# One graph network layer with all its down chunks in rounded passes, and two steps moved on VectorE and GpSimd

## The chip, the cores and the metric

The kernel runs on 1 core of one Trainium2 chip, as one launch. The metric is the device time of that core in microseconds (us), the median of several executions. In the rows PE is TensorE, DVE is VectorE, ACT is ScalarE, POOL is GpSimd and SP is SyncE, which here only issues DMAs.

## What is computed

Four blocks follow each other on x of shape (32, 256, 256), each added to x after a layer norm: a masked attention, an LSTM over the 256 steps, a graph network of three layers, and a product with an FP8 weight. The change touches the third block alone:

```python
x = node_features                       # 32 graphs, N = 256 nodes, D = 256
for l in range(3):
    si = x @ attn_w[l, :d]
    sj = x @ attn_w[l, d:]
    scores = si[:, :, None] + sj[:, None, :] + attn_b[l]
    scores = jnp.where(scores >= 0, scores, 0.2 * scores)
    attn = softmax(jnp.where(mask, scores, -inf), axis=-1)
    agg = jnp.einsum('bij,bjd->bid', attn, x)
    h = layernorm(x + agg, g1[l], beta1[l])
    ff = gelu(h @ W1[l] + b1[l]) @ W2[l] + b2[l]     # 256 -> 1024 -> 256
    x = layernorm(h + ff, g2[l], beta2[l])
```

## The kernel before

`gnn_phase` (L840) holds all nodes in SBUF (`t.nodes`) and walks over 3 layers of 32 graphs. The text calls the layers first, second and last (l = 0, 1, 2). Every engine has its own list of steps, written out by hand in a `body` per graph: graphs 0 to 2 and 28 to 31 of a layer are unrolled, graphs 3 to 27 run in a loop with the graph's number in a register (`walk`, L953). Semaphores alone tie the engines together, so each engine does its steps strictly in the order of its `body`. In one body the graph "now" goes through the two big products, while the graph "ahead" goes through attention and its first norm, "soon" gets its scores, and "behind" its second norm.

TensorE, per body (L1678): `scores` of soon; `up` of the hidden chunks 0 and 1; `turn_probs` of ahead (four transposes); `up` of 2 and 3; `aggregate` of ahead (L1598); in the first layer `down` of chunks 0 and 1; `up` of 4 to 7; some of the `down` chunks; `turn_h` of ahead (L1607); the other `down` chunks. A hidden bank is two chunks of 128 of the 1024 hidden features, so there are 4 banks, with the numbers 0 to 3. `up` splits each product into three rounded passes (L1633): upper part by upper part, rest by upper, upper by rest, with float32r operands. `down` (L1639 to L1666) does the same for banks 1 to 3, but in the first layer takes bank 0 as one full float32 product of the raw operands:

```python
FIRST = (1, 0, 0)
products = ((act_upper, w2_upper), (act_rest, w2_upper), (act_upper, w2_rest))   # q >= FIRST[l]
products = ((act_raw, w2_raw),)                                                   # q < FIRST[l]
```

Each bank that is split needs an upper part (a ScalarE copy, L1191, for the banks in `ON_ACT[l]`, which are 1, 2, 3 in the first layer; else a VectorE cast, L1399) and a rest (VectorE subtraction, L1401, in `split_act`).

VectorE, per body (L1496): `feed` and `stats2_of` of behind (L1415, L1422), `turned` of ahead (L1339: the transposed probabilities from PSUM to `probsT`, L1343), `moments2`, in later layers `split_act` of bank 0, `largest` of soon (L1326, and the sign turn L1331), `reciprocals` (L1337), `aggregated` of ahead (L1345: residual L1353, statistics L1359, L1363), `split_act` of bank 1, `pair_entered` (L1435: products with the score weights, of which only the sums are used), `as_neighbour` (L1308: L1316, L1317, L1319), the banks 2 and 3, the moments of a graph that enters or leaves, `split_hT` (L1370), `next_pair`.

ScalarE, per body in the first layer: slope of the scores, gelu (L1186) of banks 0 and 1, `norm2`, norm of an entering graph, gelu of bank 2, `norm1` of ahead (L1202), gelu of bank 3 with its upper part, `hT_out` (L1239), the exponentials of soon. In the later layers `norm1` comes after the gelu of bank 3.

GpSimd, per body: `residual` (L1068), `rsqrt2` (four tiny steps, L1041 to L1046, of which L1044 is the power), then either `enter` (first layer, L1101: the block input of graph b + 4 is added) or `leave` (last layer, L1108: the block output of graph b - 2 is added), `residual_end` (L1076), `rsqrt1`, `scale` and `move` (L1085, L1092), `rsqrt_extra`.

The tile `aw_first` (score weights of the first layer) lies over the first quarter of `act_upper`, which is free as long as bank 0 of the first layer is not split. The unused products of `pairs` go to two scratch tiles, `product[0]` and `product[1]`.

Ahead of the walk each engine has a `start`. TensorE (L1669): scores and transposes of graph 0, `aggregate(0)`, scores of graph 1, `shift_bias(0)` (L1617, 32 tiny products with the first weight), `turn_h(0)`. VectorE (L1469): ... `turned(0)`, `pair_entered(1)`, `as_neighbour(1)`, first half of `split_w1`, `aggregated(0)`, `pair_entered(2)`, `largest(1)`, and so on.

Of the kernel before, what the change touches and what calls it, by code (L numbers as in the profile page):

```python
# [15 lines left out]
P = 128  # L16
B, N, D = 32, 256, 256
NT = N // P
# [3 lines left out]
L = 3  # L22
FF = 4 * D
MC = FF // P
# [815 lines left out]
def gnn_phase(nc, t, a, hidden, masks, aside):  # L840
# [5 lines left out]
    with ExitStack() as ctx:  # L846
# [39 lines left out]
        probs, probsT = sb("probs", [P, NT, N]), sb("probsT", [P, NT, N])  # L886
        total, rtotal = tiny(NT), tiny(NT)
        r1, h, r2 = (sb(n, [P, NT, D]) for n in ("r1", "h", "r2"))
        product = [sb(f"product{s}", [P, NT, D]) for s in range(2)]
        act_at = nc.sbuf_base  # L890
        act_rest, act_upper = sb("act_rest", [P, MC, N], F32R), sb("act_upper", [P, MC, N], F32R)
        act_raw = over("act_raw", [P, MC, N], act_at)

        aw_first = over("aw_first", [P, NT, D], act_at + 4 * MC * N)
        lent = t.x[:, B - LENT:B, :, :]

        def w1_of(l):
# [34 lines left out]
        upper_by_act, upper_by_dve, act_done = (sem(n) for n in ("upper_by_act", "upper_by_dve", "act_done"))  # L932

        ON_ACT = ((1, 2, 3), (1, 3), (3,))
        FIRST = (1, 0, 0)

        def before(l, per_graph):

# [6 lines left out]
            return banks(l) - len(ON_ACT[l])  # L945

        def banks(l):
            return NB - FIRST[l]

        def w2_part(l, half):  # L950
            return slice(max(half * MC // 2, 2 * FIRST[l]), (half + 1) * MC // 2)

        def walk(eng, start, body, end):  # L953

# [22 lines left out]
        with nc.Block() as block:  # L977
# [59 lines left out]
            def _(pool):  # L1037
# [80 lines left out]
                def body(later, soon, ahead, now, behind, past):  # L1118
                    e, gone = entering(now), leaving(past)
                    residual(*now)  # L1120
                    if behind:
                        rsqrt2(*behind)
                    if e is not None:
                        enter(e)
                    if gone is not None:
                        leave(gone)
                    residual_end(*now)
                    if ahead:
                        rsqrt1(*ahead)
                    if behind:  # L1130
                        scale(*behind)
                        move(*behind)
                    if e is not None:
                        rsqrt_extra(e)
                    if gone is not None:
                        rsqrt_extra(B + gone)
# [13 lines left out]
            def _(act):  # L1150
# [77 lines left out]

                def w2_uppers(l, half):
                    act.wait_ge((w2_half_in, net_in)[half], (l + 1) * 16)  # L1230
                    part = w2_part(l, half)
                    act.activation(w2_upper[:, part, :], w2_raw[:, part, :], ACT.Copy).then_inc(w2_upper_done, 1)

                def hT_out(l, b):
# [72 lines left out]
            def _(dve):  # L1307
# [31 lines left out]
                def turned(l, b):  # L1339
                    n = l * B + b  # L1340
                    dve.wait_ge(turned_ps, n + 1)
                    after(dve, agg_ps, n)
                    dve.tensor_copy(probsT[:, :, :], turn_bank[:, :]).then_inc(turned_done, 1)  # L1343

                def aggregated(l, b):  # L1345
# [36 lines left out]
                def split_w2(l, half):  # L1382

                    dve.wait_ge(w2_upper_done, 2 * l + half + 1)
                    part = w2_part(l, half)
                    dve.tensor_tensor(w2_rest[:, part, :], w2_raw[:, part, :], w2_upper[:, part, :].bitcast(F32),
                                      ALU.subtract).then_inc(w2_done, 1)

                def split_act(l, b, part):

                    n = l * B + b
                    for q in part:
                        span = slice(2 * q, 2 * q + 2)
                        on_act = sum(k < q for k in ON_ACT[l])
                        if q in ON_ACT[l]:
                            dve.wait_ge(upper_by_act, before(l, act_uppers) + b * act_uppers(l) + on_act + 1)
                        else:
                            dve.wait_ge(gelu_done, n * NB + q + 1)
                            dve.tensor_copy(act_upper[:, span, :], act_raw[:, span, :]).then_inc(upper_by_dve, 1)  # L1399
                            dve.wait_ge(upper_by_dve, before(l, dve_uppers) + b * dve_uppers(l) + q - FIRST[l] - on_act + 1)  # L1400
                        dve.tensor_tensor(act_rest[:, span, :], act_raw[:, span, :], act_upper[:, span, :].bitcast(F32),  # L1401
                                          ALU.subtract).then_inc(act_done, 1)

# [65 lines left out]
                def start(later, soon, at):  # L1469
# [8 lines left out]
                    reciprocals(*at)  # L1478
                    moments_extra(2, 2)
                    turned(*at)  # L1480
                    pair_entered(1, 0)
                    pair_entered(1, 1)
                    as_neighbour(*soon)
                    split_w1(0, 0)
                    aggregated(*at)
                    pair_entered(2, 0)
                    pair_entered(2, 1)
                    largest(*soon)
# [7 lines left out]
                def body(later, soon, ahead, now, behind, past):  # L1496
# [9 lines left out]
                        turned(*ahead)  # L1506
                    if behind:
                        moments2(*behind)
                    if FIRST[l] == 0:
                        split_act(l, b, range(0, 1))  # L1510
                    if soon:
                        largest(*soon)
                    if ahead:
                        reciprocals(*ahead)
                        aggregated(*ahead)
                    split_act(l, b, range(1, 2))
                    entered = later and later[0] == 0
# [46 lines left out]
            def _(pe):  # L1564
# [74 lines left out]
                def down(l, b, chunks):  # L1639
# [3 lines left out]
                        after(pe, r2_done, n)  # L1643
                    for m in chunks:
                        first = isinstance(b, int) and b == 0
                        q = m // 2
                        if q >= FIRST[l]:
                            if m % 2 == 0:
                                pe.wait_ge(act_done, before(l, banks) + b * banks(l) + q - FIRST[l] + 1)
                            if first and q in (FIRST[l], NB // 2):  # L1650
                                pe.wait_ge(w2_done, 2 * l + q // (NB // 2) + 1)
                            products = ((act_upper, w2_upper), (act_rest, w2_upper), (act_upper, w2_rest))
                        else:
                            if m % 2 == 0:
                                pe.wait_ge(gelu_done, n * NB + q + 1)
                            if first and m == 0:
                                pe.wait_ge(w2_half_in, 16)
                            products = ((act_raw, w2_raw),)
                        for it in range(NT):
                            for k, (x, w) in enumerate(products):  # L1660
                                last = pe.matmul(ff_bank[:, it * D:(it + 1) * D], x[:, m, it * P:(it + 1) * P], w[:, m, :],  # L1661
# [14 lines left out]
                    turn_h(*at)  # L1676

                def body(later, soon, ahead, now, behind, past):  # L1678
                    early = 2 * FIRST[now[0]]
                    if soon:  # L1680
                        scores(*soon)
                    up(*now, range(0, 2))
                    if ahead:
                        turn_probs(*ahead)
                    up(*now, range(2, 4))
                    if ahead:
                        aggregate(*ahead)
                    if early:
                        down(*now, range(0, early))
                    up(*now, range(4, MC))  # L1690
                    turning = 4 if early and ahead and ahead[0] == now[0] else 6
                    down(*now, range(early, turning))
                    if ahead:
                        turn_h(*ahead)
                    down(*now, range(turning, MC))
                    if ahead and now[0] < ahead[0]:
                        shift_bias(ahead[0])
# [247 lines left out]
```

## Time and profile before

| | us |
|---|---|
| runs before, median of 3 (lowest to highest) | 2859.43 (2858.97 to 2859.89) |
| the profiled execution | 2855.47 |
| its span, first to last instruction | 2853.70 |
| PE busy over the span | 2599.3 (91%) |
| DVE / ACT / POOL busy | 2051.7 / 1923.1 / 1620.8 |
| mean granted TensorE clock | 0.987 of full |

The span is read in stretches: the graph network takes from about 1244 us to about 2766 us, the first layer up to about 1777 us, the second to about 2257 us, the last to the end. Matmuls are pipelined: the duration of one in a row is its latency, and the distance from one start to the next is what it costs.

### The profile page before, as it was taken

How to read it: one execution, taken by the hardware profiler on the slowest of the kernel's cores; microseconds unless marked ns; L12 is line 12 of the kernel's file. 1: busy time of each engine (PE TensorE's matmuls, PEld its weight loads, DVE VectorE, ACT ScalarE, POOL GpSimd, SP SyncE). 2: the span in 40 equal slices, each digit the busy share in tenths (PEclk: the TensorE clock that was granted, in tenths of full speed). 3: DMA queues.
4: the chain of work that ended last, by engine and by line, in shares of the span. 5: the costliest groups of instructions: out<-in, count | busy, mean ns of one | idle time of the engine just before them, and what ended most of it. 6: DMA issues, size and time to landing. Idle time of an engine off the chain costs nothing. (4 is left out here: it accounts for less than half of the span.)

```text
span 2853.7 us, 118072 instructions
## 1 busy us (share of the span) xinstructions
PE 2599.3 (91%) x44224; PEld 2380.4 (83%) x44224; DVE 2051.7 (72%) x6871; ACT 1923.1 (67%) x5044; POOL 1620.8 (57%) x2677
## 2 busy tenths in 40 slices
PE   7999999978888888869999999999999999999956
PEld 5777777767777777759999999999999999999955
DVE  7999899834444444447777777777777888888868
ACT  4667666734444444448888887778787778888734
POOL 6777777600000000027888885666666677777755
PEclk9999999999999999979999999999999999999989
DMA  3111111000000000020000011100000100000003
GB/s 93 45 37 37 37 37 46 14 11 13 13 13 13 13 13 12 12 79 27 28 24 26 28 35 44 33 7 9 9 9 10 33 28 9 7 9 9 8 8 110
DMA packets 110838, 74.60 MB, mean 26 GB/s; under 512 B 51504, under 2 KB 109360, under 8 KB 110512
## 3 DMA queue, kind: packets, MB, share of 16 engines
q1 hardware_dynamic: 96800, 61.03, 7.4%
q10 hardware_dynamic: 13968, 12.72, 1.6%
q8 instruction: 34, 0.56, 0.1%
q14 instruction: 36, 0.29, 0.0%
HBM read 51.68 MB, written 22.02 MB: 26 GB/s over the span
## 5 line engine op out<-in xcount | busy, mean ns | idle before, releaser
L1633 PE MATMUL g_H<-g_hT_upper,g_w_upper 128*128 128x256 f32 x1536 | 461.3, 300 | 0.2
L1633 PE MATMUL g_H<-g_hT_upper,g_w_rest 128*128 128x256 f32 x1536 | 434.9, 283 | 0.0
L1633 PE MATMUL g_H<-g_hT_rest,g_w_upper 128*128 128x256 f32 x1536 | 434.6, 283 | 0.0
L1661 PE MATMUL g_F<-g_w_upper,g_act_upper 128*128 128x256 f32 x1408 | 410.2, 291 | 8.1 <-DVE g_act_rest L1401 5.0
L1186 ACT ACTIVATE g_act_raw<-g_H,g_small 128x256 f32<-128x256 f32 x768 | 318.9, 470 | 125.1 <-PE g_H L1633 123.9
L758 POOL COPY l_xt<-seq 128x64 f32 x256 | 60.5, 236 | 599.8 <-PE l_O L769 596.1
L1661 PE MATMUL g_F<-g_w_upper,g_act_rest 128*128 128x256 f32 x1408 | 395.7, 281 | 0.0
L1661 PE MATMUL g_F<-g_w_rest,g_act_upper 128*128 128x256 f32 x1408 | 395.3, 281 | 0.0
L330 ACT ACTIVATE a_probs<-a_S,a_nmax 128x256 f32<-128x256 f32 x512 | 236.6, 481 | 107.2 <-DVE a_nmax L428 84.5
L797 ACT ACTIVATE l_ic<-l_G 128x128 f32<-128x128 f32 x256 | 71.1, 278 | 342.2 <-PE l_G L769 342.2
L1401 DVE TENSOR_TENSOR g_act_rest<-g_act_raw,g_act_upper 128x512 fp32r<-128x512 f32 x352 | 268.2, 763 | 45.8 <-ACT g_act_upper L1191 40.2
L1633 PEld LDWEIGHTS g_H<-g_hT_upper,g_w_upper 128*128 128x128 f32 x1536 | 293.9, 191 | 4.1 <-DVE g_hT_rest L1370 1.2
L1633 PEld LDWEIGHTS g_H<-g_hT_rest,g_w_upper 128*128 128x128 f32 x1536 | 294.3, 192 | 2.5
L1633 PEld LDWEIGHTS g_H<-g_hT_upper,g_w_rest 128*128 128x128 f32 x1536 | 293.8, 191 | 0.0
L1661 PEld LDWEIGHTS g_F<-g_w_upper,g_act_upper 128*128 128x128 f32 x1408 | 265.7, 189 | 22.5 <-DVE g_act_rest L1401 22.1
L1661 PEld LDWEIGHTS g_F<-g_w_upper,g_act_rest 128*128 128x128 f32 x1408 | 265.4, 189 | 0.0
L1661 PEld LDWEIGHTS g_F<-g_w_rest,g_act_upper 128*128 128x128 f32 x1408 | 265.1, 188 | 0.0
L769 PE MATMUL l_G<-wh,l_hT 128*32 128x128 f32 x4096 | 165.6, 279 | 106.6 <-DVE l_hT L831 106.0
L816 DVE SCALAR_TENSOR_TENSOR l_fresh<-l_ic 128x64 f32<-128x64 f32 x256 | 57.6, 225 | 278.1 <-ACT l_ic L797 278.1
L1044 POOL TENSOR_TENSOR g_small<-g_small,eps_power 128x2 f32<-128x2 f32 x256 | 218.3, 853 | 20.0
L428 DVE CUSTOM_DVE_ANT_0 a_S<-a_S,a_mask 128x256 f32<-128x256 f32 x512 | 200.3, 461 | 30.7 <-PE a_S L610 25.7
L769 PEld LDWEIGHTS l_G<-wh,l_hT 128*32 128x32 f32 x4096 | 96.6, 109 | 147.9 <-DVE l_hT L831 147.7
(223 smaller groups left out, 8161.8 us busy)
## 6 DMA issues: line engine op xcount, KB each, us to landing
gmask<-masks ACTq DMA_DIRECT2D x97, 128.0 KB, 2.0
x<-in_x_dram SPq DMA_DIRECT2D x32, 256.0 KB, 3.1
a_adj<-in_adj_dram SPq DMA_DIRECT2D x32, 256.0 KB, 2.8
hidden<-l_hs SPq DMA_DIRECT2D x512, 16.0 KB, 1.4
seq<-hidden SPq DMA_DIRECT2D x32, 256.0 KB, 2.7
out_dram<-q_res SPq DMA_DIRECT2D x32, 256.0 KB, 2.1
masks<-gmask SPq DMA_DIRECT2D x32, 128.0 KB, 1.7
g_w_raw<-in_L_gnn_W_dram SPq DMA_DIRECT2D x6, 512.0 KB, 3.9
```

What stands on the lines that cost most here:

```text
L330: last = act.activation(probs[h % PROBS][:, it, :], score_bank[h % HG][:, it * N:(it + 1) * N], ACT.Exp, scale=-1.0, bias=nmax[:, h, it:it ...
L428: last = dve.tensor_tensor_reduce(out=score_bank[h % HG][:, part], in0=score_bank[h % HG][:, part], in1=mask[i][:, part], scale=1.0, scala ...
L758: pool.tensor_copy(xt[i][:, :, :], t.seq[:, :, s * 2 + i, :]).then_inc(xt_done, 1)
L769: last = pe.matmul(bank[j * B:(j + 1) * B, 0:(gates.stop - gates.start) * HQ], x[:, c, :], w[:, c, gates, j * HQ:(j + 1) * HQ], start=Fals ...
L797: act.activation(ic[:, :, :], ic_bank[u % 2][:, 0:2 * HQ], ACT.Tanh).then_inc(ic_done, 1)
L816: dve.scalar_tensor_tensor(out=fresh[:, :], in0=ic[:, 0, :], scalar=1.0, in1=ic[:, 1, :], op0=ALU.add, op1=ALU.mult)
L1044: pool.tensor_tensor(rstd[:, :, 0], veps[:, :, 0], t.power[:, :], ALU.pow).then_inc(rstd_done, 1)
L1186: last = act.activation(act_raw[:, 2 * q + i, :], hidden_bank[q][:, i * N:(i + 1) * N], ACT.Gelu, bias=b1_shifted[:, 2 * q + i:2 * q + i + 1])
L1401: dve.tensor_tensor(act_rest[:, span, :], act_raw[:, span, :], act_upper[:, span, :].bitcast(F32), ALU.subtract).then_inc(act_done, 1)
L1633: last = pe.matmul(hidden_bank[m // 2][:, m % 2 * N:(m % 2 + 1) * N], w[:, c, m * P:(m + 1) * P], x[:, c, :], start=(c == 0 and k == 0), s ...
L1661: last = pe.matmul(ff_bank[:, it * D:(it + 1) * D], x[:, m, it * P:(it + 1) * P], w[:, m, :], start=(m == 0 and it == 0 and k == 0), stop= ...
```

## The change

In the first layer bank 0 of `down` is taken in three rounded passes too, after all of `up`, with its upper part and rest made by VectorE between `reciprocals` and `aggregated`. `aw_first` gets a tile of its own, in place of `product[1]`, and the unused products of the second score weight go into `probsT`; so `turned` waits for the sums that wrote there before, and in `start` `aggregated(0)` comes before `pair_entered(1)`. In the last layer `leave` stands before `rsqrt2` on GpSimd.

```diff
-        product = [sb(f"product{s}", [P, NT, D]) for s in range(2)]
+        product, aw_first = (sb("product", [P, NT, D]), probsT), sb("aw_first", [P, NT, D])
-        aw_first = over("aw_first", [P, NT, D], act_at + 4 * MC * N)
-        FIRST = (1, 0, 0)
...
                 def body(later, soon, ahead, now, behind, past):        # GpSimd
                     e, gone = entering(now), leaving(past)
                     residual(*now)
+                    if gone is not None:
+                        leave(gone)
                     if behind:
                         rsqrt2(*behind)
                     if e is not None:
                         enter(e)
-                    if gone is not None:
-                        leave(gone)
                     residual_end(*now)
...
                     dve.wait_ge(turned_ps, n + 1)                       # VectorE, turned
                     after(dve, agg_ps, n)
+                    if l == 0:
+                        dve.wait_ge(extra_done, min(b + 2, B) if isinstance(b, int) and b > 0 else 1 if isinstance(b, int) else b + 2)
+                    if l < L - 1 or isinstance(b, int) and b < 4:
+                        after(dve, pair_done, 2 * (n - 3))
                     dve.tensor_copy(probsT[:, :, :], turn_bank[:, :]).then_inc(turned_done, 1)
...
                     turned(*at)                                         # VectorE, start
+                    split_w1(0, 0)
+                    aggregated(*at)
                     pair_entered(1, 0)
                     pair_entered(1, 1)
                     as_neighbour(*soon)
-                    split_w1(0, 0)
-                    aggregated(*at)
...
-                    if FIRST[l] == 0:                                   # VectorE, body
+                    if l > 0:
                         split_act(l, b, range(0, 1))
                     if soon:
                         largest(*soon)
                     if ahead:
                         reciprocals(*ahead)
+                    if l == 0:
+                        split_act(l, b, range(0, 1))
+                    if ahead:
                         aggregated(*ahead)
                     split_act(l, b, range(1, 2))
...
                     if ahead:                                           # TensorE, body
                         aggregate(*ahead)
-                    if early:
-                        down(*now, range(0, early))
                     up(*now, range(4, MC))
-                    turning = 4 if early and ahead and ahead[0] == now[0] else 6
-                    down(*now, range(early, turning))
+                    turning = 4 if now[0] == 0 and ahead[0] == 0 else 6
+                    down(*now, range(0, turning))
                     if ahead:
                         turn_h(*ahead)
                     down(*now, range(turning, MC))
```

The rest of the diff follows from FIRST being gone: counts of banks, the halves of the second weight (its first half is now split whole in `start`), and `down` with one kind of product.

## Rows read from the trace of the kernel before

**Rows 1.** Line L1571, once per graph, in loops of layers: count, ns, first and last start.

```profile
L1571 PE MATMUL g_S<-gmask,identb x19: 390/390/390, 1430.6 to 1707.5; 128*128 128x512 bf16 x19
...
L1571 PE MATMUL g_S<-gmask,identb x21: 390/390/390, 1851.2 to 2145.3; 128*128 128x512 bf16 x21
...
L1571 PE MATMUL g_S<-gmask,identb x21: 390/390/390, 2333.0 to 2631.9; 128*128 128x512 bf16 x21
```

**Rows 2.** Timeline of TensorE, first layer: start, us, line, out<-in, count.

```profile
1559.42 1.89 PE L1661 MATMUL g_F<-g_w_raw,g_act_raw 128*128 128x256 f32 x8
...
1567.05 0.28 PE L1661 MATMUL g_F<-g_w_upper,g_act_rest 128*128 128x256 f32 x1
...
1567.17 0.28 PE L1661 MATMUL g_F<-g_w_rest,g_act_upper 128*128 128x256 f32 x1
...
1567.56 0.39 PE L1661 MATMUL g_F<-g_w_upper,g_act_upper 128*128 128x256 f32 x1
```

**Rows 3.** Timeline of VectorE in the same graph, [idle before and its releaser].

```profile
1559.73 0.88 DVE L1353 SCALAR_TENSOR_TENSOR g_r<-g_A,g_small,seq 128x256 f32<-128x256 f32 x2 [1.41 <-PE g_A L1598]
...
1561.82 0.67 DVE L1401 TENSOR_TENSOR g_act_rest<-g_act_raw,g_act_upper 128x512 fp32r<-128x512 f32 x1
...
1566.67 0.83 DVE L1401 TENSOR_TENSOR g_act_rest<-g_act_raw,g_act_upper 128x512 fp32r<-128x512 f32 x1 [1.24 <-ACT g_act_upper L1191]
```

**Rows 4.** Timeline of GpSimd in the same graph.

```profile
1558.89 1.28 POOL L1101 TENSOR_TENSOR x<-x,seq  x1
...
1560.12 1.42 POOL L1076 TENSOR_TENSOR g_h<-g_h,g_beta_row 128x256 f32<-128x256 f32 x2
...
1561.98 0.57 POOL L1041 TENSOR_TENSOR g_small<-g_small,eps_power 128x2 f32<-128x2 f32 x1 [0.44 <-DVE g_small L1363]
...
1563.81 0.19 POOL L1046 TENSOR_TENSOR g_small<-g_small 128x2 f32<-128x2 f32 x1
```

**Rows 5.** Timeline of ScalarE in the same graph: norm1.

```profile
1564.18 1.08 ACT L1202 ACTIVATE g_r<-g_r,g_small 128x256 f32<-128x256 f32 x2
```

**Rows 6.** Timeline of VectorE and GpSimd in an unrolled graph of the second layer.

```profile
2209.85 0.69 DVE L1401 TENSOR_TENSOR g_act_rest<-g_act_raw,g_act_upper 128x512 fp32r<-128x512 f32 x1
2209.93 0.66 POOL L1046 TENSOR_TENSOR g_small<-g_small 128x2 f32<-128x2 f32 x1
```

**Rows 7.** Timeline of one graph of the last layer, several engines.

```profile
2484.02 1.43 POOL L1068 TENSOR_TENSOR g_h<-g_r,g_g_row 128x256 f32<-128x256 f32 x2 [0.20 <-issue]
...
2486.48 0.43 DVE L1399 CAST g_act_upper<-g_act_raw 128x512 fp32r<-128x512 f32 x1 [0.30 <-ACT g_act_raw L1186]
...
2487.75 1.29 POOL L1108 TENSOR_TENSOR x<-x,seq  x1
...
2489.35 0.88 DVE L1353 SCALAR_TENSOR_TENSOR g_r<-g_A,g_small,seq 128x256 f32<-128x256 f32 x2 [0.22 <-issue]
...
2492.63 0.39 PE L1661 MATMUL g_F<-g_w_upper,g_act_upper 128*128 128x256 f32 x1
```

**Rows 8.** Line L1331 in the first, then the last layer: ns min/median/max.

```profile
L1331 DVE TENSOR_SCALAR g_small<-g_small x31: 169/169/171, 1296.2 to 1758.2; 128x2 f32<-128x2 f32 x31
...
L1331 DVE TENSOR_SCALAR g_small<-g_small x25: 609/704/711, 2294.2 to 2652.8; 128x2 f32<-128x2 f32 x25
```

**Rows 9.** Timeline of the start: VectorE, then TensorE.

```profile
1268.51 0.87 DVE L1353 SCALAR_TENSOR_TENSOR g_r<-g_A,g_small,seq 128x256 f32<-128x256 f32 x2
...
1273.05 0.16 DVE L1319 TENSOR_TENSOR g_parts<-pair,g_parts 128x2 fp32r<-128x2 f32 x1
...
1268.86 4.21 PE L1617 MATMUL g_T<-g_small,g_act_raw 128*128 128x1 f32 x32
1273.69 1.12 PE L1607 MATMUL g_A<-ident,g_r 128*128 128x128 f32 x4 [0.62 <-ACT g_r L1202]
```

**Rows 10.** Windows of the start: stretch, us, PE busy, granted clock, DMA share, GB/s.

```profile
1268.40:1271.70 3.30, 3.30 (x32) 1.00 0.14 40
1271.80:1278.40 6.60, 5.85 (x26) 0.50 0.06 20
```

More of the change, by code:

```diff
@@ L947, in banks, with w2_part @@
         def banks(l):
-            return NB - FIRST[l]
-        def w2_part(l, half):
-            return slice(max(half * MC // 2, 2 * FIRST[l]), (half + 1) * MC // 2)
+            return NB
+        def w2_part(half):
+            return slice(half * MC // 2, (half + 1) * MC // 2)
         def walk(eng, start, body, end):
@@ L1230, in w2_uppers @@
                     act.wait_ge((w2_half_in, net_in)[half], (l + 1) * 16)
-                    part = w2_part(l, half)
+                    part = w2_part(half)
                     act.activation(w2_upper[:, part, :], w2_raw[:, part, :], ACT.Copy).then_inc(w2_upper_done, 1)
@@ L1384, in split_w2 @@
                     dve.wait_ge(w2_upper_done, 2 * l + half + 1)
-                    part = w2_part(l, half)
+                    part = w2_part(half)
                     dve.tensor_tensor(w2_rest[:, part, :], w2_raw[:, part, :], w2_upper[:, part, :].bitcast(F32),
@@ L1399, in split_act @@
                             dve.tensor_copy(act_upper[:, span, :], act_raw[:, span, :]).then_inc(upper_by_dve, 1)
-                            dve.wait_ge(upper_by_dve, before(l, dve_uppers) + b * dve_uppers(l) + q - FIRST[l] - on_act + 1)
+                            dve.wait_ge(upper_by_dve, before(l, dve_uppers) + b * dve_uppers(l) + q - on_act + 1)
                         dve.tensor_tensor(act_rest[:, span, :], act_raw[:, span, :], act_upper[:, span, :].bitcast(F32),
@@ L1645, in down @@
                         first = isinstance(b, int) and b == 0
[L1646 to L1658, printed above, removed]
+                        if m % 2 == 0:
+                            pe.wait_ge(act_done, n * NB + m // 2 + 1)
+                        if first and m % (MC // 2) == 0:
+                            pe.wait_ge(w2_done, 2 * l + m // (MC // 2) + 1)
+                        products = ((act_upper, w2_upper), (act_rest, w2_upper), (act_upper, w2_rest))
                         for it in range(NT):
@@ L1678, in body @@
                 def body(later, soon, ahead, now, behind, past):
-                    early = 2 * FIRST[now[0]]
                     if soon:
```

## The prediction, made before the changed kernel was built or run

> **What bounds the kernel now.** I read the page's busy shares first (the table of times: TensorE 91%), then the line that runs once per graph, in the loop of each layer, because it gives the time of one graph: (1707.5 - 1430.6) / 18 = 15.38 us in the first layer, 294.1 / 20 = 14.71 in the second, 298.9 / 20 = 14.95 in the last [rows 1]. Then the timelines of one graph, engine by engine. The second layer already does on TensorE what the first will do after the change: all eight down chunks in three passes. Its 14.71 is therefore TensorE's own floor for a graph of the changed first layer, 0.67 below today's.
>
> Where are those 0.67? The full product of bank 0 is eight records in 1.89 us, latency of the last included; twelve rounded passes at 0.12 from start to start are 1.44. That is 0.3 to 0.45, and I take 0.3, as the latency of the last record is hidden [rows 2]. The rest is a stall: the matmul at 1567.56 starts 0.39 after the one before, where 0.12 is usual, and its own 0.39 instead of 0.28 is the mark of a restart, 0.27 + 0.11 = 0.38 [rows 2]. 0.3 + 0.38 is 0.68, and the two layers agree.
>
> The stall is the end of a chain that begins at `aggregate` and not at a bank of `up`. VectorE waits 1.41 us for `aggregate` and starts `aggregated` at 1559.73 [rows 3]; GpSimd's `rsqrt1` runs from 1561.98 to 1564.00 [rows 4]; ScalarE's `norm1` starts at 1564.18 [rows 5] and the gelu of bank 3 stands behind it; VectorE waits 1.24 us for that bank's upper part and subtracts from 1566.67 to 1567.50 [rows 3]; TensorE goes on at 1567.56 [rows 2]. A shorter TensorE list alone only makes this stall longer. What counts is whether the change moves the chain.
>
> **The change, part by part.**
>
> *TensorE, first layer:* -0.3 us a graph of work, all of it turned into waiting while the chain stands. So 0 by itself; -0.67 if the chain gets that much shorter.
>
> *Bank 0 on VectorE.* It adds a cast of 0.43 [rows 7] and a subtraction of 0.69 [rows 6], some 1.15 together with the step between them. They stand in the 1.41 in which VectorE waits for `aggregate`, from 1558.32 on. The added waits of `turned` have no row. The nearest are the 0.20 and 0.22 us that the profile puts down to issue [rows 7]; the bounds are 0 and 0.3, I take 0.2. `turned` itself has cover, and 1558.32 + 0.2 + 0.1 + 1.15 = 1559.77 against 1559.73 for `aggregated`: nothing is lost on VectorE. If that cover were gone, each 0.1 would cost 0.1 a graph.
>
> *What these two do to GpSimd* is the larger point. Today the last step of `rsqrt2` takes some 0.2 like its twin at 1563.81 and is done at about 1558.86, and `enter` follows at 1558.89 [rows 4]. Where that step was issued 0.08 after such a subtraction, it took 0.66 and ended with it [rows 6]. The new pair of instructions makes this the usual case: the step ends with bank 0's subtraction, near 1559.70, and `enter` and `residual_end` behind it end near 1562.35 where they end at 1561.54 today [rows 4]. Then bank 1's subtraction, due at 1561.82 [rows 3], meets a wide GpSimd operation and waits for it: it ends near 1562.9, not at 1562.49. `rsqrt1` is behind that again: its first step ends today at 1562.55, 0.06 after that subtraction [rows 3, 4]. So `rsqrt1` is 0.4 later. `norm1` gets 0.13 back, since today it starts 0.17 after `rsqrt1` for ScalarE is still busy with bank 2, and bank 2 now comes 1.4 us earlier [rows 4, 5]. The last subtraction of the chain meets GpSimd's wide steps too (0.83 against 0.67 [rows 3]), and these are 0.4 late. Between 0.27 and 0.4 I take **+0.33 a graph**; the lower bound is -0.13 (nothing in GpSimd's way), the upper 0.43. It holds for the graphs that have an `enter`, 1 to 27: 27 x 0.33 = **+8.9 us**, bounds -3.5 and +11.6. The DMAs that follow `enter` are issued 0.8 later and are needed a graph later: 0.
>
> *The start.* `aggregated(0)` now precedes `pair_entered(1)` and `as_neighbour(1)`. The scores of graph 1 wait for the latter, and on TensorE they stand ahead of `shift_bias(0)` and `turn_h(0)`. `aggregated(0)` itself gains 0.1 at most (1268.4), as it needs `aggregate`, done just after 1268.2. From its start to the end of the last step of an `as_neighbour` are 4.7 us today (1268.51 to 1273.21 [rows 9]), with a `largest` of 0.9 between that will not be there: the scores can start at 1268.4 + 3.8 = 1272.2 and `shift_bias` at 1273.3, not at 1268.86. Today that step takes 4.21, 2.84 of it up to 1271.70 at the full clock and 1.37 at half [rows 9, 10]. As it stands it would end at 1277.5; all at half the clock it is 2 x 2.84 + 1.37 = 7.05 and ends at 1280.4. `turn_h` is at 1273.69 today [rows 9]: +3.8 or +6.7. The granted clock fell to 0.50 after a stretch of idle time and tiny products [rows 10], and there is more of that now; I take **+6.5 us**, bounds 3.8 and 7. ScalarE's `norm1(0)` behind the scores of graph 1 ends by 1275.2 and is covered by `shift_bias`. Splitting the first half of the second weight whole (0.6 more on VectorE, 0.4 on ScalarE) lies in waits of over 1 us there: 0.
>
> *Last layer.* `leave` today runs from 2487.75 to 2489.04 [rows 7], and the sign turn L1331 falls into it: 0.70 in all the loop's graphs, 0.17 in the first layer [rows 8]. That holds up `aggregated` (2489.35) and so the subtraction of bank 1, for which TensorE waits at 2492.63 [rows 7]: 14.95 - 14.71 = 0.24 a graph [rows 1]. After the change `leave` follows `residual` at once, 2485.45 to 2486.74 [rows 7]. There it delays the cast of bank 0, due at 2486.48, by 0.1 (at most 0.26), and L1331 is out of its way: -0.53 + 0.1 = -0.43 for `aggregated`, more than the 0.24 that TensorE can use. Behind `leave` are `rsqrt2` and `residual_end`, some 0.8 later; `norm2` waits for them and the gelu of bank 2 behind it, whose cast on VectorE comes over a microsecond later: covered. **-0.24 x 28 = -6.7 us.** The other bound: L1331 now meets `residual_end`, as late as ever or 0.25 later: 0 to +7.
>
> *Second layer and crossings:* one more wait in `turned`, 0.1 us, on a VectorE that waits for TensorE: 0. The crossing into the second layer: 1 us either way.
>
> Sum: 6.5 + 8.9 - 6.7 = **+8.7 us**. Against the profiled execution's 2855.47 (span 2853.70) this is 2864.2; that execution lies 4.0 below the median of the runs, so for the median 2859.43 + 8.7 = **2868.1**, rounded to 2868.
>
> The step on which the sign hangs is who holds up whom between VectorE and GpSimd. In the rows a subtraction with both inputs in SBUF held up a tiny GpSimd step for its whole length [rows 6], and a GpSimd addition held up a tiny VectorE one [rows 8]. The Trainium skill (SBUF — State Buffer, Who interferes with whom) states that such instructions exclude each other whole, and that the order of issue decides. By that rule L1331, issued shortly before `residual_end`, goes free and the last layer's term is the -6.7 of the sum; by the row alone, in which all 25 graphs are held up, it would be 0, and the sum 2875. The trace agrees with the rule as far as these rows go.
>
> **The rivals.**
>
> 1. *The first layer reaches TensorE's floor* (faster). Place: `rsqrt1` and bank 1's subtraction. If the first step of `rsqrt1` is issued ahead of that subtraction, it is not held up: today this costs it 0.57 - 0.2 = 0.37 [rows 4] and as much again in the next steps, and with 0.13 on ScalarE the chain shortens by over 0.67. Then 27 x -0.67 = -18.1, and 6.5 - 18.1 - 6.7 = -18.3: 2841. For it: the second layer runs at 14.71 with the same work [rows 1]. Against: the subtraction is issued first today [rows 3, 4], and GpSimd only gets later. Chance 0.12.
> 2. *GpSimd is not held up far enough to matter:* -3.5 in the first layer, total -3.7, 2856. It needs `enter` to begin by about 1559.2. Chance 0.15.
> 3. *`leave` in its new place gains nothing or does harm:* 0 to +7 instead of -6.7, total +15.4 to +22: 2875 to 2882. This is also the case that the move does not do what it says. It decides within 0.1 us, between L1331 and `residual_end`. Chance 0.18.
> 4. *The later `turned` knocks the second layer off its floor*, as L1331 meets `residual_end` there: 0.53 a graph [rows 8] in 25 graphs, +13, total +22: 2881. Chance 0.10.
>
> **How the numbers follow.** The forecast has 0.45, with a range of its own of 2860 to 2873. A difference of 0.2% (5.7 us) is about what a measurement of this kernel can tell from none. Faster by more than that (below 2853.7): rival 1 and a little of rival 2, 0.15. Within it (up to 2865.1): most of rival 2 and the lower part of the forecast, 0.28. Slower: the rest, 0.57. The range reaches from rival 2 to rivals 3 and 4, leaving out rival 1 and the far side of rival 4: 2852 to 2882.
>
> **What would show it.** In the changed profile: `turn_h(0)` in the start 4 to 7 us later; the first layer's graphs at 15.5 to 15.8 us, the last subtraction still ending just ahead of TensorE's restart, L1046 of `rsqrt2` at 0.6 and more; the second layer at 14.71; the last layer near 14.71 with L1331 at 0.17. Wrong if the first layer comes below 15.3, or if L1331 is still at 0.7 in the last.

## The result, and the profile of the changed kernel

The changed kernel takes **2867.41 us** (median of 7 runs, 2865.04 to 2871.37) where the kernel before, run beside it, takes 2859.43 (7 runs, 2857.17 to 2865.75). The ratio is 1.0026, its 95% interval 1.0016 to 1.0036: slower by 8.0 us, a little more than the 0.2% that a measurement of this kernel can tell from nothing. The profiled execution took 2867.76 us with a span of 2866.0. One of the twelve executions of experiment 4's kernel took 3236.83 us at a mean granted clock of 0.746, and its ratio leaves that one out.

The line that runs once per graph in this trace is the last residual, VectorE's `r2` (L1415 before, L1417 now); many records of the line used before the prediction are missing from it. First, by that line and in stretches inside the loops of layers 1, 2 and 3 (count, ns, first and last start):

```profile
L1417 DVE TENSOR_TENSOR g_r<-g_F,g_h x19: 684/685/693, 1410.4 to 1693.3; 128x512 f32<-128x512 f32 x19
...
L1417 DVE TENSOR_TENSOR g_r<-g_F,g_h x20: 684/686/689, 1865.6 to 2145.1; 128x512 f32<-128x512 f32 x20
...
L1417 DVE TENSOR_TENSOR g_r<-g_F,g_h x23: 691/692/693, 2347.2 to 2670.8; 128x512 f32<-128x512 f32 x23
```

A graph takes 282.9 / 18 = 15.72 us in the first layer, 279.5 / 19 = 14.71 in the second, 323.6 / 22 = 14.71 in the last; before it was 15.38, 14.71 and 14.95 [rows 1]. So the first layer lost some 0.33 (0.32 by the medians in experiment 3) and the last gained 0.24, as two steps of the prediction have it. The starts of the same line cut the whole span into sections, from the LSTM's end (the start of its last transpose, L831) to the end (us, worked out from the traces):

```
                    LSTM to    layer 1  between  layer 2  between  layer 3  last r2
                    first r2   32 r2             32 r2             32 r2    to the end
before                49.1      484.5     15.5    465.1     16.1    461.7    118.8
after                 56.7      491.9     14.6    466.2     16.5    456.0    121.8
after - before        +7.6       +7.5     -0.9     +1.0     +0.4     -5.7     +3.0
```

The last column is code that the change doesn't touch. In the ten single executions of this study it lies between 118.8 and 122.8 without order, and the profiled execution of before has the lowest: part of why that one lies 4.0 below its median. Without it, and with layer 1 and the crossing behind it taken together, the change costs 7.6 + 6.6 + 1.4 - 5.7 = 9.9 us in these two traces and 8.0 between the medians.

**The first layer.** One graph, timelines of VectorE, GpSimd, ScalarE and TensorE (start, us, line, out<-in, count, [idle before and its releaser]):

```profile
1569.28 0.69 DVE L1345 COPY g_probsT<-g_T 128x512 f32<-128x512 f32 x1
...
1571.41 0.69 DVE L1403 TENSOR_TENSOR g_act_rest<-g_act_raw,g_act_upper 128x512 fp32r<-128x512 f32 x1
1572.28 0.88 DVE L1355 SCALAR_TENSOR_TENSOR g_r<-g_A,g_small,seq 128x256 f32<-128x256 f32 x2 [0.17 <-PE g_A L1603]
...
1574.36 1.00 DVE L1403 TENSOR_TENSOR g_act_rest<-g_act_raw,g_act_upper 128x512 fp32r<-128x512 f32 x1
...
1579.41 0.95 DVE L1403 TENSOR_TENSOR g_act_rest<-g_act_raw,g_act_upper 128x512 fp32r<-128x512 f32 x1 [1.12 <-ACT g_act_upper L1189]
...
1571.50 0.66 POOL L1044 TENSOR_TENSOR g_small<-g_small 128x2 f32<-128x2 f32 x1
1572.12 1.29 POOL L1099 TENSOR_TENSOR x<-x,seq  x1
1573.38 1.43 POOL L1074 TENSOR_TENSOR g_h<-g_h,g_beta_row 128x256 f32<-128x256 f32 x2
1574.78 0.64 POOL L1039 TENSOR_TENSOR g_small<-g_small,eps_power 128x2 f32<-128x2 f32 x1
...
1576.90 1.09 ACT L1200 ACTIVATE g_r<-g_r,g_small 128x256 f32<-128x256 f32 x2 [1.24 <-POOL g_small L1044]
...
1579.84 0.28 PE L1658 MATMUL g_F<-g_w_rest,g_act_upper 128*128 128x256 f32 x1
1580.42 0.39 PE L1658 MATMUL g_F<-g_w_upper,g_act_upper 128*128 128x256 f32 x1 [0.30 <-DVE g_act_rest L1403]
```

Bank 0's subtraction (1571.41) holds the last step of `rsqrt2` for 0.66, `enter` (L1099) and `residual_end` (L1074) follow late and end at 1574.81. Bank 1's subtraction, due at 1574.36, meets them and takes 1.00 instead of 0.67 [rows 3]; `rsqrt1`'s first step ends 0.06 after it. TensorE still stands still ahead of its last two chunks, 0.58 from start to start where it was 0.39 [rows 2]. The same chain binds as before, and it is longer.

**The start** (TensorE's and VectorE's timeline, then windows: stretch, us, PE busy, granted clock, DMA share, GB/s):

```profile
1271.59 0.61 PE L1576 MATMUL g_S<-gmask,identb 128*128 128x512 bf16 x1 [4.43 <-DVE g_parts L1317]
...
1272.85 6.82 PE L1622 MATMUL g_T<-g_small,g_act_raw 128*128 128x1 f32 x32
1279.53 1.09 PE L1612 MATMUL g_A<-ident,g_r 128*128 128x128 f32 x4
...
1267.20 0.88 DVE L1355 SCALAR_TENSOR_TENSOR g_r<-g_A,g_small,seq 128x256 f32<-128x256 f32 x2 [2.23 <-PE g_A L1603]
...
1271.37 0.16 DVE L1317 TENSOR_TENSOR g_parts<-pair,g_parts 128x2 fp32r<-128x2 f32 x1
```

```profile
1271.80:1275.00 3.20, 3.20 (x16) 0.50 0.12 41
1275.00:1278.40 3.40, 3.40 (x17) 0.50 0.00 0
1278.40:1282.00 3.60, 3.50 (x14) 0.50 0.00 0
```

TensorE waits 4.43 us for `as_neighbour`; `shift_bias(0)` then takes 6.82, all of it at a granted clock of 0.50 (the 1.2 GHz level), where the first 2.84 us of it went at full clock before [rows 9, 10].

By `turn_h(0)` 6.4 of the 7.6 us are there (it starts 30.72 us after the LSTM's end before, 37.15 now). From it to the first `up` are 2.5 us in both kernels. The other 1.2 us come in graph 0 itself, from the first `up` (1276.21 before, 1282.04 now) to the first `r2`. Timelines of VectorE, then GpSimd, in the changed kernel:

```profile
1287.06 0.95 DVE L1401 CAST g_act_upper<-g_act_raw 128x512 fp32r<-128x512 f32 x1
1288.05 1.67 DVE L1403 TENSOR_TENSOR g_act_rest<-g_act_raw,g_act_upper 128x512 fp32r<-128x512 f32 x1
1289.64 0.87 DVE L1355 SCALAR_TENSOR_TENSOR g_r<-g_A,g_small,seq 128x256 f32<-128x256 f32 x2
...
1287.69 1.48 POOL L1099 TENSOR_TENSOR x<-x,seq 128x512 f32<-128x512 f32 x1
```

The new subtraction of bank 0 takes 1.67 beside `enter`, for 0.69 in the loop, and `aggregated` starts 7.60 after the first `up`, for 6.36 before.

**The last layer** (timelines of GpSimd and VectorE in one graph, then L1329, the sign turn that was L1331, in a stretch of that layer's loop):

```profile
2495.26 1.43 POOL L1066 TENSOR_TENSOR g_h<-g_r,g_g_row 128x256 f32<-128x256 f32 x2 [0.20 <-DVE g_r L1417]
2496.64 1.30 POOL L1106 TENSOR_TENSOR x<-x,seq  x1
...
2499.95 1.43 POOL L1074 TENSOR_TENSOR g_h<-g_h,g_beta_row 128x256 f32<-128x256 f32 x2
...
2498.02 0.43 DVE L1401 CAST g_act_upper<-g_act_raw 128x512 fp32r<-128x512 f32 x1 [0.29 <-ACT g_act_raw L1184]
...
2499.89 0.17 DVE L1329 TENSOR_SCALAR g_small<-g_small 128x2 f32<-128x2 f32 x1
2499.97 0.16 DVE L1335 RECIPROCAL g_small<-g_small 128x2 f32<-128x2 f32 x1
2500.35 0.88 DVE L1355 SCALAR_TENSOR_TENSOR g_r<-g_A,g_small,seq 128x256 f32<-128x256 f32 x2 [0.22 <-DVE g_small L1335]
```

```profile
L1329 DVE TENSOR_SCALAR g_small<-g_small x27: 169/170/757, 2309.1 to 2691.6; 128x2 f32<-128x2 f32 x27
```

`leave` (L1106) now ends at 2497.95, and the cast of bank 0 starts at 2498.02, not held up by it. The sign turn is issued 0.06 us ahead of `residual_end` and takes 0.17; its median in the layer is 0.170, against 0.704 before [rows 8].

### The profile page after: what moved, and what is told of

The parts are those of the page before. It is cut to its first block and busy times, and to the rows that moved or that the text cites. A ratio compares the mean times of both kernels' runs of the same rounds, so it can differ in the third digit from the quotient of the medians.

```text
span 2866.0 us, 118375 instructions
## 1 busy us (share of the span) xinstructions
PE 2595.1 (91%) x44257; PEld 2381.5 (83%) x44352; DVE 2084.6 (73%) x6935; ACT 1928.5 (67%) x5044; POOL 1669.9 (58%) x2677
## 5 line engine op out<-in xcount | busy, mean ns | idle before, releaser
L1658 PE MATMUL g_F<-g_w_upper,g_act_upper 128*128 128x256 f32 x1536 | 443.6, 289 | 13.4 <-DVE g_act_rest L1403 12.9
L1658 PE MATMUL g_F<-g_w_upper,g_act_rest 128*128 128x256 f32 x1536 | 431.7, 281 | 0.0
L1658 PE MATMUL g_F<-g_w_rest,g_act_upper 128*128 128x256 f32 x1536 | 431.0, 281 | 0.0
L1403 DVE TENSOR_TENSOR g_act_rest<-g_act_raw,g_act_upper 128x512 fp32r<-128x512 f32 x384 | 301.1, 784 | 44.5 <-ACT g_act_upper L1189 37.7
L1658 PEld LDWEIGHTS g_F<-g_w_upper,g_act_upper 128*128 128x128 f32 x1536 | 289.8, 189 | 23.1 <-DVE g_act_rest L1403 23.0
L1658 PEld LDWEIGHTS g_F<-g_w_upper,g_act_rest 128*128 128x128 f32 x1536 | 289.6, 189 | 0.0
L1658 PEld LDWEIGHTS g_F<-g_w_rest,g_act_upper 128*128 128x128 f32 x1536 | 289.3, 188 | 0.0
L1042 POOL TENSOR_TENSOR g_small<-g_small,eps_power 128x2 f32<-128x2 f32 x256 | 242.4, 947 | 20.0
```

The lines of the kernel that those rows point to most:

```text
L1042: pool.tensor_tensor(rstd[:, :, 0], veps[:, :, 0], t.power[:, :], ALU.pow).then_inc(rstd_done, 1)
```

## The experiments

**1. The two parts by themselves: the leaving sum alone, on the kernel before.**

```diff
                     residual(*now)
+                    if gone is not None:
+                        leave(gone)
                     if behind:
                         rsqrt2(*behind)
                     if e is not None:
                         enter(e)
-                    if gone is not None:
-                        leave(gone)
```

> The kernel before with leave moved ahead of rsqrt2, and nothing else. Theory (the sign turn L1331 escapes leave): the last layer's graphs go from 14.95 to 14.71 us, L1331 from 0.70 to 0.17 us, the other layers stay at 15.38 and 14.71; 28 graphs give -6 to -7 us, about 2853. Rival (the last layer's gain in the changed kernel comes from elsewhere, for example from bank counts or scratch tiles): 14.95 stays, no change in the total.

Measured: 2851.89 us (11 runs) against 2856.68 for before beside it, ratio 0.998 [0.9971, 0.9989]. The loops take 15.39, 14.71 and 14.71 us a graph, the last layer's section 455.9. It is the one part of the change that gains, 4.8 us between the medians, and this kernel is faster than both others.

**2. And the reverse: the changed kernel with the leaving sum back in its old place.**

```diff
                     residual(*now)
-                    if gone is not None:
-                        leave(gone)
                     if behind:
                         rsqrt2(*behind)
                     if e is not None:
                         enter(e)
+                    if gone is not None:
+                        leave(gone)
```

> The changed kernel with leave in its old place. Theory: the last layer is at 14.95 us again with L1331 at 0.70, +6 to +7 us against the changed kernel, about 2872; first layer 15.71 unchanged. Rival (the two parts of the change help each other): last layer other than 14.95.

Measured: 2873.66 us (4 runs), ratio 1.0049 [1.0033, 1.0064] to before (2860.63). The last layer is back at 14.96 a graph, the first stays at 15.70. The sign turn, in the last layer's loop, is held up again:

```profile
L1329 DVE TENSOR_SCALAR g_small<-g_small x27: 609/707/721, 2309.9 to 2699.3; 128x2 f32<-128x2 f32 x27
```

The parts don't touch each other: the move is worth 5.8 us of the last layer's section in the one kernel (461.7 to 455.9) and 6.1 in the other (462.1 to 456.0), and what it doesn't touch costs the rest.

**3. The first layer: is it `enter` being late?** `enter` adds only the first half of its rows and so ends 0.56 earlier.

```diff
-  pool.tensor_tensor(t.x[:, e, :, :], t.x[:, e, :, :], t.nodes[:, e, :, :], ALU.add).then_inc(extra_x, 1)
+  pool.tensor_tensor(t.x[:, e, 0:1, :], t.x[:, e, 0:1, :], t.nodes[:, e, 0:1, :], ALU.add).then_inc(extra_x, 1)
```

> The changed kernel with enter adding only the first half of each graph's rows (the other half of the block input is left out), so that it lasts 0.65 us less. Theory (bank 1's subtraction waits for GpSimd's residual_end, which is late behind enter): residual_end ends before 1.0 us subtraction is issued, that takes 0.67 again, rsqrt1 and norm1 are 0.3 earlier, first layer 15.35 to 15.45 us instead of 15.71. Rival (VectorE's extra 1.15 us alone): 15.7.

Measured: 15.39 us a graph in the first layer (one execution, 2854.62 us in all). GpSimd's, then VectorE's timeline in one graph of it:

```profile
1566.40 0.73 POOL L1099 TENSOR_TENSOR x<-x,seq  x1
1567.09 1.44 POOL L1074 TENSOR_TENSOR g_h<-g_h,g_beta_row 128x256 f32<-128x256 f32 x2
...
1568.65 0.67 DVE L1403 TENSOR_TENSOR g_act_rest<-g_act_raw,g_act_upper 128x512 fp32r<-128x512 f32 x1
```

`residual_end` is over at 1568.53, bank 1's subtraction starts at 1568.65 and takes 0.67. The whole 0.32 is gone with 0.56 us of GpSimd's lateness. How the chain shares the 0.32 out is seen by cutting a graph at four places of it (us, medians over 22 graphs of the first layer's loop; from `r2` to `aggregated`, to `norm1`, to the end of the last subtraction, to the next `r2`):

```
                 r2 to        to       to end of last   to next    graph
                 aggregated   norm1    subtraction      r2
before             4.68        4.44        3.32          2.93      15.39
after              4.69        4.63        3.46          2.93      15.71
enter_half         4.69        4.31        3.45          2.93      15.39
own_scratch        4.69        4.44        3.46          2.93      15.52
enter_later        4.69        4.31        3.78          2.93      15.70
```

After minus before is 0.19 + 0.14. The 0.19 is `rsqrt1`; the 0.14 is the last subtraction, whose own time goes from 0.822 to 0.949 as it meets a wide GpSimd step. The other two pieces don't change at all. In `enter_half` the last subtraction is as long as in the changed kernel (0.94); the whole 0.32 is gained ahead of `norm1`, which starts 0.13 sooner after `aggregated` than it did before (4.31 for 4.44).

**4. Are the waits added to `turned` and the start's order part of it?** The unused products of the pair step get two scratch tiles of their own (bfloat16, so that they fit), the added waits fall away, and `aggregated(0)` goes back behind `as_neighbour(1)`.

```diff
-  product, aw_first = (sb("product", [P, NT, D]), probsT), sb("aw_first", [P, NT, D])
+  product, aw_first = [sb(f"product{s}", [P, NT, D], BF16) for s in range(2)], sb("aw_first", [P, NT, D])
...
-  if l == 0:
...
-  if l < L - 1 or isinstance(b, int) and b < 4:
-      after(dve, pair_done, 2 * (n - 3))
...
   turned(*at)
-  split_w1(0, 0)
-  aggregated(*at)
   pair_entered(1, 0)
   pair_entered(1, 1)
   as_neighbour(*soon)
+  split_w1(0, 0)
+  aggregated(*at)
```

> The changed kernel, but the unused products go to two bfloat16 scratch tiles of their own, so that turned needs no added waits and the start has its old order. Theory: the start gives back 7 us (turn_h(0) where it was before); turned is 0.2 us earlier, so enter begins 0.2 earlier and holds up bank 1's subtraction 0.2 less: first layer 15.50 to 15.55 instead of 15.71, another -4 us; about 2856. Rival (VectorE's 1.15 us of extra work is itself the cost in the first layer): start -7 us, first layer still 15.71, about 2860.

Measured: 2858.86 us (12 runs), ratio 1.0003 [0.9994, 1.0012]. The first layer is at 15.52, as expected. From the start of `r2` to that of `turned`'s copy are 1.51 us here and 1.69 in the changed kernel (1567.59 to 1569.28): the added waits cost 0.18 a graph on VectorE, and that is 0.19 of the 0.32 in the table, through bank 0's subtraction, `rsqrt2` and `enter`.

The start did not come back to the 49.1 us from the LSTM to the first `r2`: it took 52.9. TensorE's timeline, then a window:

```profile
1268.81 6.82 PE L1618 MATMUL g_T<-g_small,g_act_raw 128*128 128x1 f32 x32
1275.49 1.09 PE L1608 MATMUL g_A<-ident,g_r 128*128 128x128 f32 x4
```

```profile
1268.40:1271.70 3.30, 3.30 (x18) 0.50 0.12 40
```

The order is that of before, and `shift_bias(0)` starts at 1268.81 as it did (1268.86 [rows 9]). But TensorE was granted half the clock there, where before had 1.00 in the same stretch [rows 10], though the steps ahead of it are the same and went at 0.50 in both. Counted from the LSTM's end, `turn_h(0)` starts at 30.72 us in the kernel before, at 33.39 here and at 37.15 in the changed kernel. So the 7.6 us of the start are three things: 37.15 - 33.39 = 3.76 for the order, with `shift_bias` at 0.50 in both; 33.39 - 30.72 = 2.67 between two executions of one order, most of it the clock (experiment 8 has this start too, its `shift_bias` took 4.40, and its `turn_h(0)` starts at 31.39); and 1.16 in graph 0 itself, which this kernel has as well (17.04 us from the first `up` to the first `r2`, 17.05 in the changed kernel, 15.88 before). In experiment 3, with half an `enter`, these 17.05 are 16.47.

**5. The order of the start on TensorE:** the changed kernel, with `shift_bias(0)` ahead of the scores of graph 1.

```diff
   aggregate(*at)
-  scores(*soon)
   shift_bias(0)
+  scores(*soon)
   turn_h(*at)
```

> The changed kernel with shift_bias(0) ahead of the scores of graph 1 on TensorE's start. Theory (the start is later because shift_bias waits behind scores that wait for as_neighbour): shift_bias runs while VectorE does aggregated and as_neighbour; turn_h(0) comes about 4 us earlier in the start, first result of graph 0 at 52 to 53 us after the LSTM's end instead of 56.7. Rival (the start is late through the clock or VectorE alone): 56 or more.

Measured: 2865.97 us (one execution), 54.7 from the LSTM to the first `r2`: 2.0 less, not some 4. TensorE's timeline:

```profile
1267.13 6.83 PE L1622 MATMUL g_T<-g_small,g_act_raw 128*128 128x1 f32 x32
1273.82 0.59 PE L1576 MATMUL g_S<-gmask,identb 128*128 128x512 bf16 x1
...
1277.16 1.12 PE L1612 MATMUL g_A<-ident,g_r 128*128 128x128 f32 x4 [1.90 <-ACT g_r L1200]
```

`shift_bias` is out of the wait for `as_neighbour`, at half clock from end to end again. `turn_h` then waits 1.90 for `norm1(0)`, which stands on ScalarE behind the scores of graph 1. That ScalarE was covered, as the prediction has it, is true only while `shift_bias` comes second.

**6. `enter` behind `rsqrt1`,** so that `rsqrt1` need not wait for it.

```diff
                     if behind:
                         rsqrt2(*behind)
-                    if e is not None:
-                        enter(e)
                     residual_end(*now)
                     if ahead:
                         rsqrt1(*ahead)
+                    if e is not None:
+                        enter(e)
```

> The changed kernel with enter moved behind rsqrt1 on GpSimd. Theory (the late enter and residual_end hold up bank 1's subtraction and rsqrt1): residual_end ends before that subtraction is due, the chain is as long as before the change or 0.1 shorter, first layer 15.3 to 15.4 us instead of 15.71 (up to 15.5 if enter now meets the subtractions of banks 2 and 3), -6 to -11 us against the changed kernel. Rival (the added VectorE work or the order on TensorE lengthens the graph): first layer stays at 15.7.

Measured: 2868.51 us (4 runs), ratio 1.004 [1.0025, 1.0054]; the first layer at 15.70, a miss. VectorE's, GpSimd's and TensorE's timeline:

```profile
1578.64 0.67 DVE L1403 TENSOR_TENSOR g_act_rest<-g_act_raw,g_act_upper 128x512 fp32r<-128x512 f32 x1
...
1580.95 1.25 DVE L1317 TENSOR_TENSOR g_parts<-pair,g_parts 128x2 fp32r<-128x2 f32 x1
1582.12 0.68 DVE L1403 TENSOR_TENSOR g_act_rest<-g_act_raw,g_act_upper 128x512 fp32r<-128x512 f32 x1
1583.36 1.27 DVE L1403 TENSOR_TENSOR g_act_rest<-g_act_raw,g_act_upper 128x512 fp32r<-128x512 f32 x1 [0.57 <-ACT g_act_upper L1189]
...
1580.86 1.32 POOL L1099 TENSOR_TENSOR x<-x,seq  x1
...
1582.85 0.39 PE L1658 MATMUL g_F<-g_w_upper,g_act_upper 128*128 128x256 f32 x1 [0.19 <-DVE g_act_rest L1403]
...
1584.69 0.38 PE L1658 MATMUL g_F<-g_w_upper,g_act_upper 128*128 128x256 f32 x1 [0.16 <-DVE g_act_rest L1403]
```

Its first half came true: bank 1's subtraction takes 0.67 and `norm1` comes 4.31 after `aggregated`, 0.32 sooner (the table). All of it is lost behind that: `enter` holds up the 128x2 step of `as_neighbour` for 1.25 and so bank 2, and the shifted `scale` makes bank 3's subtraction 1.27 long. TensorE now waits twice, for each of these subtractions.

**7. `norm1` behind the gelu of bank 3,** and `turn_h` behind six chunks, as the second layer has them, in the changed kernel.

```diff
-                    early = now[0] == 0 and not crossing
+                    early = False
...
-                    turning = 4 if now[0] == 0 and ahead[0] == 0 else 6
+                    turning = 6
```

> The changed kernel with the first layer in the order of the later ones: on ScalarE norm1 behind the gelu of bank 3, on TensorE turn_h ahead of the last two down chunks alone. Theory (the stall comes from the chain aggregate, norm1, gelu of bank 3, and not from any engine's load): the gelu of bank 3 no longer waits for norm1, TensorE runs without that stall, first layer 14.71 to 15.0 us, -19 to -27 us, 2840 to 2849. Rival (ScalarE or VectorE is full in the first layer): 15.3 or more, at most -11 us.

Measured: 2859.82 us (10 runs), ratio 1.0009 [1.0, 1.0018]; the first layer at 15.49, not at 14.71 to 15.0. VectorE's, TensorE's, then GpSimd's timeline:

```profile
1576.02 0.70 DVE L1317 TENSOR_TENSOR g_parts<-pair,g_parts 128x2 fp32r<-128x2 f32 x1
1576.65 1.82 DVE L1403 TENSOR_TENSOR g_act_rest<-g_act_raw,g_act_upper 128x512 fp32r<-128x512 f32 x2
...
1577.38 0.39 PE L1658 MATMUL g_F<-g_w_upper,g_act_upper 128*128 128x256 f32 x1 [0.54 <-DVE g_act_rest L1403]
...
1575.92 1.99 POOL L1083 TENSOR_TENSOR seq<-g_r,g_g_row 128x256 f32 x2
```

The chain through `norm1` is cut, and the next one is 0.22 a graph shorter: bank 2's subtraction behind the four pair products and `as_neighbour` on VectorE. TensorE stands 0.81 from start to start for it (1576.57 to 1577.38). GpSimd has its part here too: the last step of `as_neighbour` takes 0.70 beside `scale`, which was issued 0.10 ahead of it, and 0.16 in the start.

**8. And those moved too:** experiments 4 and 7 together, with bank 2's subtraction ahead of the pair products and bank 3's ahead of `as_neighbour` (the changes of 4 and 7 are not shown again).

```diff
   split_act(l, b, range(1, 2))
   entered = later and later[0] == 0
+  if first:
+      split_w2(l, 1)
+  split_act(l, b, range(2, 3))
   if entered:
       pair_entered(later[1], 0)
       pair_entered(later[1], 1)
-      as_neighbour(*later)
-  if first:
-      split_w2(l, 1)
-  split_act(l, b, range(2, 3))
   if later and not entered:
       as_neighbour(*later)
   split_act(l, b, range(3, NB))
+  if entered:
+      as_neighbour(*later)
```

> The kernel with own scratch tiles and old start, norm1 behind the gelu of bank 3, turn_h ahead of the last two chunks, and on VectorE the subtractions of banks 2 and 3 ahead of pair_entered and as_neighbour in the first layer. Theory (what is left of the stall in the run with norm1 late is bank 2's subtraction, which stands behind pair_entered and as_neighbour): first layer 14.71 to 14.85 us, 27 x -0.7 = -18 to -21 us against the kernel with own scratch, about 2838 to 2842. Rival (another wait takes its place, of ScalarE or of GpSimd's late sums): 15.2 or more, above 2850.

Measured: 2872.06 us (5 runs), ratio 1.0041 [1.0027, 1.0055]; the first layer at 16.22, the worst of all. VectorE's, then TensorE's timeline:

```profile
1564.11 0.96 DVE L1433 SCALAR_TENSOR_TENSOR g_product<-seq,g_aw_first 128x256 bf16<-128x256 f32 x1
...
1565.88 1.25 DVE L1399 TENSOR_TENSOR g_act_rest<-g_act_raw,g_act_upper 128x512 fp32r<-128x512 f32 x1
...
1567.19 0.39 PE L1655 MATMUL g_F<-g_w_upper,g_act_upper 128*128 128x256 f32 x1 [0.43 <-DVE g_act_rest L1399]
...
1569.97 0.39 PE L1635 MATMUL g_H<-g_hT_upper,g_w_upper 128*128 128x256 f32 x1 [0.40 <-DVE g_hT_rest L1368]
```

The pair products now run beside GpSimd's `scale` and two of them take 0.95 instead of 0.42; bank 3's subtraction meets `scale`'s successor and takes 1.25, and what VectorE makes for the next graph's `up` is late behind it.

## Why the prediction was right, and where it was off

- **The chain of the first layer, +0.33 a graph:** measured +0.32 (28 graphs at that are 9.0 of the section, and the last graph is 1.6 shorter, 20.68 for 22.28; with the changed kernel's steps there, experiments 2, 6 and 5 have 20.69, 21.36 and 21.92, so at least a part of that is a difference between executions), by the steps named. The last step of `rsqrt2` takes 0.66, `enter` begins behind it, bank 1's subtraction waits, `rsqrt1` follows it. The shares are a little different: `rsqrt1`'s end 0.32 later instead of 0.4, 0.13 of it given back by ScalarE as forecast, and 0.14 on the last subtraction. Experiment 3 shows that the way leads through GpSimd's lateness: a shorter `enter` alone brings the graph back to 15.39, all of it ahead of `norm1`, while the 0.14 on the last subtraction stays.
- **The waits of `turned`,** taken at 0.2 and costed at nothing on VectorE: they take 0.18, and on VectorE they are indeed covered (`aggregated` 4.69 after `r2`, 4.68 before). But they make more than half of the 0.32, by way of GpSimd. The cover named was that of one engine; a second one read the same delay without cover. The sum has it right only because it counted GpSimd from the delayed subtraction on.
- **The start, +6.5, bounds 3.8 and 7:** +7.6, above the upper bound, so this term was mis-sized. Up to `turn_h` it was right: the scores wait for `as_neighbour` (4.4 us from `aggregated`, not 3.8), `shift_bias` runs wholly at half clock (6.82), `turn_h` comes 5.8 later, 6.4 if counted from the LSTM's end. The sum stopped there, and the first layer's term begins with graph 1. Graph 0 is in neither, though it has an `enter` and the new cast and subtraction too: 1.2 us. The step "bounds 3.8 and 7" also took the clock as a consequence of the order. In the five kernels with the new order (the changed one and experiments 2, 3, 6 and 7) `shift_bias` took 6.82 each time, but experiment 4 has it at half clock in the old order as well.
- **The last layer, -6.7:** -5.7 in the trace, -5.8 and -6.1 in the two experiments. L1329 goes free, 14.95 becomes 14.71 in the loop. The term was 28 graphs at 0.24; the section gained 24 times that.
- **Who waits for whom** was the step on which the sign hung, and it held: the sign turn, issued 0.06 ahead of `residual_end`, takes 0.17 in its place and 0.71 in the old one. The Trainium skill (SBUF — State Buffer, Who interferes with whom) says that issue order decides who blocks; these rows agree. A reciprocal (0.16) and the reading of PSUM in `turned` (0.69) were not lengthened beside wide GpSimd steps (`residual_end` and `residual`).
- **The second layer and the crossings, 0:** -0.9 + 1.0 + 0.4 = 0.5, each within the 1 us either way that was allowed. Experiment 1's kernel, whose steps there are those of before, has 466.1 and 16.5 as well, so the +1.0 and +0.4 need no cause in the change.
- **The rivals.** That the first layer reaches TensorE's floor (2841) did not happen, and experiments 6 to 8 show three moves that don't get there: behind the chain through `norm1` another stands, and in 6 and 8 the steps that were moved met others of GpSimd. That GpSimd is not held up far enough (2856) is what experiment 3 makes by force. That `leave` gains nothing or that the second layer leaves its floor, neither is seen.
- **The sum, +8.7 for +8.0,** is closer than its terms. In the two traces the start came out 1.1 higher, the first layer with its crossing 2.3 lower, the second with its crossing 1.4 higher and the last 1.0 higher (9.9 for 8.7). That these partly cancel is luck.

Left open: what decides the granted clock in the start. In the four kernels that keep the old order there, the 32 matmuls of `shift_bias(0)` took 4.21 (before), 4.65 (experiment 1), 4.40 (8) and 6.82 us (4), in one profiled execution each; no run here sets the clock on purpose.

## What to carry to other kernels

A step moved into an idle gap of VectorE was not free here, because it held up one of GpSimd: where both work on SBUF, ask which instruction of the other it will hold up, and follow that one's queue to the next meeting. A cheap change of order off the bounding engine (the leaving sum, which frees one tiny instruction, 0.70 to 0.17 us) was worth more than the three-pass rewrite that shortened the bounding engine's own work, because that engine was waiting anyway. Two parts that pull in opposite directions should be timed apart before they are timed together: here one alone is faster by 0.2% and the sum slower by 0.26%.

## What the runs showed that was not expected

- The same TensorE work in the same order was granted 1.00 in one execution and 0.50 in another over 3.3 us of the start; the 32 tiny matmuls of `shift_bias` took 4.21 and 6.82 us. Some 2 to 2.7 us of a single trace's start hang on that.
- A 128x2 step of VectorE that takes 0.16 us by itself took 1.25 beside a GpSimd sum of 1.32 that was issued 0.09 ahead of it: the length of a tiny instruction here is that of its neighbour.
- Graph 0 of the first layer paid 1.2 us for what cost 0.3 in the loop: its bank 0 is split while `residual` and `enter` run, and the subtraction takes 1.67 instead of 0.69.
- The three attempts to move steps out of the first layer's chain gave 15.70, 15.49 and 16.22 us a graph for 15.71. Each move took one delay away, and most or all of it, once more than that, came back at other instructions.
